# Inverse softmax sums spread on chip by two products, and layer 1's output projection moved behind its last value products

## The edit

- Layer 0, second 512 queries: the inverse sums no longer go through DRAM. VectorE builds three small tiles at the start of the expert stage, spreads the inverted 128x64 tile to 128x512 after its place in the row, TensorE sends it to the heads' rows by two products of 128x512 into PSUM (behind gate and up of chunk 2), and VectorE multiplies the heads by it (before chunk 3). The store, the two broadcast loads and GpSimd's multiplication of this half are gone; the first half keeps them. SyncE no longer waits for those loads before it loads the weights of chunk 8, and loads the rows of positions after the weights of chunk 14 and not before those of chunk 8.
- Layer 0's first projection product goes to the PSUM bank of the finished sums instead of a score slot, one block of scores later.
- Layer 1: the output projection, three products of which stood between the last scores, stands wholly behind the last value products; the last group of heads is divided in one go of 512 columns. Fewer idle products follow (4 for 14), and tiles 0 and 1 are normalised before tiles 2 and 3 are joined.
- Idle products are added around the first maxima of layer 1 (2 and 5), and two more before its own maxima and before its first transpose, which moves one step ahead.

```diff
-AT_FIRST_SUMS = 1
+AT_FIRST_SUMS = 2
-BUSY_BEFORE_TURN, BUSY_BEFORE_MAXIMA = (8, 2), (5, 2)
+BUSY_BEFORE_TURN, BUSY_BEFORE_MAXIMA = (8, 4), (5, 4)
+AT_POSITIONS = 14
...
 def retired_by(layer, i):
-    return ({0: 2, 1: 2} if layer == 0 else {1: 2, 2: 2, 0: 1}).get(i)
+    return {1: 2, 2: 2, 0: 1}.get(i) if layer else None
...
 def projections_of(layer, k, n):
-    if k != len(tasks_of(layer)) - 1:
+    if layer or k != len(tasks_of(layer)) - 1:
         return []
...
-    return {6: [("P", k, 1), ("P", k, 2)], 7: [("P", k, 3)]}.get(n, [])
+    return []
...
         if s[0] == "V" and s[2] == len(blocks_of(layer, qc)) - 1:
             outs.append(("O", s[1]))
-            if layer == 1 and s[1] == len(tasks) - 1:
-                c.step(("P", s[1], 0))
...
-    order.insert(order.index(("F", 0)) + 2, ("T", 0))
+    order.insert(order.index(("F", 0)) + 2 - layer, ("T", 0))
...
         if layer:
+            keep_busy(nc, t, 2, 2)
             t["first_maxima"].scores(pe, 8)
+            keep_busy(nc, t, 2, 5)
             t["first_maxima"].scores(pe, 9)
...
-        self.pieces = [(0, 0, 4), (0, 2, 5), (1, 0, 6), (1, 2, 5)] if layer == 0 else [(0, s, 3 + s) for s in range(CT)]
+        self.pieces = [(0, 0, 6), (0, 2, 5), (1, 0, 6), (1, 2, 5)] if layer == 0 else [(0, s, 3 + s) for s in range(CT)]
...
+    def make_spreaders(self, dve):
+        nc, t = self.nc, self.t
+        spare = t["heads"][:, 3]
+        groups, heads = spare[:, 0:P // NH], spare[:, P // NH:P // NH + NH]
+        t["den_group"], t["den_spread"], t["head_rows"] = groups, t["heads"][:, 2], spare[:, C // 2:C].rearrange("p (c m) -> p c m", c=DC)
+        ident = t["ident"][:]
+        nc.vector.reduce_sum(groups, ident.rearrange("p (h a) -> p a h", h=NH), axis=AX_X)
+        dve.wait_ge(t["vector_linked"], linked(t, nc.vector.reduce_sum(heads, ident.rearrange("p (h a) -> p h a", h=NH), axis=AX_X)))
+        made = nc.vector.tensor_copy(t["head_rows"].rearrange("p c (h d) -> p (c h) d", d=HD),
+                                     heads.rearrange("p (h o) -> p h o", o=1).to_broadcast([P, NH, HD]))
+        dve.wait_ge(t["vector_linked"], linked(t, made))
+
+    def spread(self, dve):
+        nc, t = self.nc, self.t
+        den, width = t["den"][:, 1], t["den"].shape[-1]
+        dve.wait_ge(self.den_loaded, 16 * 2)
+        dve.wait_ge(t["vector_linked"], linked(t, nc.vector.reciprocal(den, den)))
+        nc.vector.tensor_tensor(t["den_spread"].rearrange("p (a t) -> p a t", t=width),
+                                den.rearrange("p (o t) -> p o t", o=1).to_broadcast([P, C // width, width]),
+                                t["den_group"].rearrange("p (a o) -> p a o", o=1).to_broadcast([P, C // width, width]),
+                                ALU.mult).then_inc(self.spread_made, 1)
+
+    def broadcast(self, pe):
+        nc, t = self.nc, self.t
+        pe.wait_ge(self.spread_made, 1)
+        for c in range(DC):
+            nc.tensor.matmul(t["psum"][:, 3 + c, :], t["head_rows"][:, c], t["den_spread"], start=True, stop=True,
+                             skip_group_check=True).then_inc(self.broadcast_made, 1)
+
+    def scale_from_psum(self, dve):
+        nc, t = self.nc, self.t
+        headsT = t["headsT"]
+        for k, (_, qc) in enumerate(self.tasks):
+            if qc == 1:
+                dve.wait_ge(self.sums_arrived[k % 2], 16 * GH * (k // 2 + 1))
+        for c in range(DC):
+            dve.wait_ge(self.broadcast_made, c + 1)
+            nc.vector.tensor_tensor(headsT[:, 1, c], headsT[:, 1, c], t["psum"][:, 3 + c, :], ALU.mult).then_inc(self.scaled, 1)
...
         if layer == 0 and i == 0:
+            pe.wait_ge(self.heads_left, len(self.tasks) - 1)
...
     def last_product(self, pe, i):
-        pe.wait_ge(self.scaled, NG + i)
+        pe.wait_ge(self.scaled, NG)
...
         for f in range(FIRST_IN_FLIGHT, slots):
-            if f == FIRST_IN_FLIGHT + 4:
-                t["position_rows"](sp)
-                sp.wait_ge(out0.inverse_loaded, 16 * DC * 2)
             load(sp, f)
...
+            if f == AT_POSITIONS:
+                t["position_rows"](sp)
 
     def gpsimd(pool):
         out0.root(pool, 1)
-        out0.scale(pool, 1)
...
     def vector(dve):
+        out0.make_spreaders(dve)
...
             if f == AT_INVERT:
-                out0.invert(dve, 1)
+                out0.spread(dve)
+            if f == AT_INVERT + 2:
+                out0.scale_from_psum(dve)
...
+            if f == AT_INVERT + 1:
+                out0.broadcast(pe)
             if f == AT_PRODUCT:
                 for i in (2, 3):
                     out0.product(pe, i)
...
     def vector(dve):
-        for g in range(NG - 1):
+        for g in range(NG):
             out1.divide(dve, g, slice(0, C))
-        for k in range(tiles):
-            out1.divide(dve, NG - 1, slice(k * P, (k + 1) * P))
...
         join_out(0)
         moments(0)
+        normalise(0)
         join_out(1)
-        normalise(0)
         moments(1)
...
     def tensor(pe):
-        for k in range(tiles):
-            out1.last_product(pe, k)
         pe.wait_ge(t["scores_free1"], t["units1"])
-        keep_busy(nc, t, 2, 14)
+        for u in range(pairs):
+            for k in range(2 * u, 2 * u + 2):
+                out1.product(pe, k)
+            for k in range(2 * u, 2 * u + 2):
+                out1.last_product(pe, k)
+        keep_busy(nc, t, 2, 4)
```

More of the change, by code:

```diff
@@ L1385, in __init__ @@
         if layer == 0:
-            self.den_loaded, self.inverted, self.inverse_stored, self.inverse_loaded = (sem(f"o{layer}_{name}") for name in (
-                "den_loaded", "inverted", "inverse_stored", "inverse_loaded"))
+            (self.den_loaded, self.inverted, self.inverse_stored, self.inverse_loaded, self.spread_made,
+             self.broadcast_made) = (sem(f"o{layer}_{name}") for name in (
+                 "den_loaded", "inverted", "inverse_stored", "inverse_loaded", "spread_made", "broadcast_made"))
         self.residual = t["x_own"] if layer else t["x"]
@@ L1472, in product @@
         if layer == 0 and i == 0:
+            pe.wait_ge(self.heads_left, len(self.tasks) - 1)
             pe.wait_ge(t["pool_chain"], t["prepared"])
-        if layer and i == 1:
+        if layer and i == 0:
             pe.wait_ge(t["heads_centred"], 1)
```

## The program it belongs to

```python
x = L0_attn_x                                          # (4, 1024, 256)
x = x + ln(attn0(ln(x), w_qkv, b_qkv, w_out, b_out))   # causal, 16 heads of 16
x = x + ln(experts(ln(x), topk_idx, topk_weight, gate, up, down))   # 16 experts, 256 tokens routed
x = x + ln(attn1(ln(x), w_qkv, b_qkv, w_proj, b_proj)) # causal with ALiBi bias
x = x + ln(binary_linear(ln(x), weight, bias))
# attn: softmax(q k^T) v, divided by the sum of the exponentials, then the output projection
```

## The kernel as it stood

| what | value |
|---|---|
| times of three runs | 382.74, 401.78 and 403.55 us (median 401.78) |
| profiled execution, its own time | 382.9 us |
| its span, slowest core (core 7) | 381.1 us (cores 376.2 to 381.1) |
| mean granted TensorE clock, core 7 | 0.979 |
| busy on core 7: PE, DVE, ACT, POOL | 347.5, 249.3, 165.4, 66.9 us |

### Its profile

One profiled execution on the slowest core, in us unless ns is written; L12 is line 12 of the kernel. 1 busy time (PEld: TensorE's weight loads), 2 busy tenths in 40 slices (PEclk: granted clock), 3 DMA queues, 4 the chain that ended last, 5 costly groups with the idle time before them and its releaser, 6 DMA issues.

```text
span 381.1 us, 6710 instructions; the slowest of 8 cores (376.2 to 381.1 us)
## 1 busy us (share of the span) xinstructions
PE 347.5 (91%) x2696; PEld 198.6 (52%) x2696; DVE 249.3 (65%) x440; ACT 165.4 (43%) x236; POOL 66.9 (18%) x115
## 2 busy tenths in 40 slices
PE   8999998999899899799949999999997899998984
PEld 3463644544334343337838887658665344444643
DVE  3478699888898986043712882455767888896082
ACT  1444403665666657865100113321332066668422
POOL 8204750132201003423121020000100000000032
PEclk9999999999999999999987999999999799999998
DMA  6325000010000722002867990000002000000001
GB/s 166 96 60 173 2 2 3 4 31 17 22 2 3 200 67 75 7 10 71 176 123 198 243 295 2 1 2 0 0 2 55 3 2 3 2 2 5 2 0 55
DMA packets 19420, 20.78 MB, mean 55 GB/s; under 512 B 4605, under 2 KB 14909, under 8 KB 19390
## 3 DMA queue, kind: packets, MB, share of 16 engines
q1 hardware_dynamic: 17726, 18.20, 18.6%
q0 software_dynamic: 1664, 2.17, 2.4%
HBM read 17.91 MB, written 0.67 MB: 49 GB/s over the span
## 4 chain that ended last, share of the span: by engine, by line
PE 70%; DVE 11%; ACT 9%; issue 5%; DMA 2%; POOL 2%; POOLq 0%; SPq 0%; DVEq 0%; ACTq 0%
PE psum L1222 12%; PE psum L1720 8%; ACT prob L1248 7%; PE psum L1209 7%; PE psum L982 6%; PE psum L1182 5%; DVE tops L1271 5%; PE psum L1144 5%; PE psum L999 4%; PE psum L1031 4%; PE psum L1732 4%; PE psum L483 4%; PE psum L1498 4%; DMA inverses<-den 2%; PE psum L1154 1%
## 5 line engine op out<-in xcount | busy, mean ns | idle before, releaser
L1248 ACT ACTIVATE prob<-psum 128x1024 f32<-128x1024 f32 (+3 forms) x128 | 110.1, 892 | 79.3 <-PE psum L1209 77.9
L1271 DVE TENSOR_REDUCE tops<-psum 128x2 f32<-128x1024 f32 (+3 forms) x110 | 121.6, 1144 | 16.9 <-PE psum L1182 16.4
L1222 PE MATMUL psum<-prob,val 128*32 128x512 f32 (+7 forms) x640 | 61.8, 465 | 1.0 <-ACT prob L1248 0.9
L1209 PE MATMUL psum<-qT,kT 64*128 64x512 f32 (+7 forms) x320 | 55.8, 388 | 2.5 <-DVE tops L1271 1.5
L1182 PE MATMUL psum<-kT,qT 64*128 64x512 f32 (+3 forms) x264 | 50.5, 407 | 1.4 <-ACT prob L1248 1.3
L1621 ACT ACTIVATE prob<-psum 128x256 f32<-128x256 f32 x22 | 8.5, 384 | 64.3 <-PE psum L1720 64.3
L524 POOL TENSOR_SCALAR shifted<-moments 128x2 f32<-128x2 f32 (+1 forms) x18 | 4.0, 221 | 179.5 <-ACT scratch L510 95.6
L1209 PEld LDWEIGHTS psum<-qT,kT 64*128 64x128 f32 x320 | 28.1, 189 | 12.7 <-DVE tops L1271 7.1
L1311 POOL DMA_DIRECT2D norm<-heads x32 | 15.9, 504 | 89.6 <-ACT heads L1257 89.4
L1182 PEld LDWEIGHTS psum<-kT,qT 64*128 64x128 f32 x264 | 23.7, 190 | 11.9 <-ACT prob L1248 5.9
L982 PE MATMUL psum<-normT,w_qkv 128*128 128x512 f32 (+2 forms) x80 | 28.1, 480 | 1.4 <-ACT normT L887 0.7
(11 more groups left out here) (131 smaller groups left out, 437.6 us busy)
## 6 DMA issues: line engine op xcount, KB each, us to landing
prob<-in_w_in SPq DMA_DIRECT2D x14, 256.0 KB, 5.0
prob<-in_w_down SPq DMA_DIRECT2D x14, 128.0 KB, 5.0
w_qkv<-in_w_in SPq DMA_DIRECT2D x6, 256.0 KB, 5.1
norm<-heads POOLq DMA_DIRECT2D x32, 32.0 KB, 1.8
scratch<-in_w_down SPq DMA_DIRECT2D x8, 128.0 KB, 5.5
normT<-inverses POOLq DMA_DIRECT2D x4, 256.0 KB, 5.7
w_qkv<-in_w_qkv SPq DMA_DIRECT2D x1, 768.0 KB
x<-in_x SPq DMA_DIRECT2D x2, 256.0 KB, 3.3
```

The costliest lines, as they stand in the source:

```text
L1209: last = nc.tensor.matmul(psum[:, slot_bank(s) + half, (a - a0) * (q1 - q0):(a - a0 + 1) * (q1 - q0)], kT[halves[half], g, a, kb * P:(kb + ...
L1222: last = nc.tensor.matmul(accs[h * VW:(h + 1) * VW, k % 2, q0 - qc * C:C], val[:, g, kb, h * VW:(h + 1) * VW], prob[:, v % PROBS, h // 2, ...
L1248: nc.scalar.activation(prob[:, v % PROBS, a0:a0 + per, :, 0:q1 - q0].rearrange("p a h q -> p h a q"), psum[:, slot_bank(s):slot_bank(s) + ...
L1271: nc.vector.reduce_max(tops[:, k, 0 if masked else 1, :, a0:a0 + per, j], psum[:, slot_bank(s):slot_bank(s) + 2, 0:per * keys] .rearrange( ...
```

## Timing with the edit

Faster: a run takes 2.8% less time than it did.

| what | before | after |
|---|---|---|
| times | 382.74 and 383.56 us | 372.15 to 372.59 us (4 runs, median 372.41) |
| profiled span, slowest core | 381.1 us (core 7) | 370.4 us (core 3; cores 368.0 to 370.4) |
| mean granted clock of that core | 0.979 | 0.993 |
| PE, DVE, ACT, POOL busy | 347.5, 249.3, 165.4, 66.9 us | 344.5, 250.0, 165.4, 62.4 us |

Ratio of the times 0.9719, 95% interval 0.9696 to 0.9743: the change made the kernel faster by 2.8%. The two other times of before, 401.78 and 403.55 us, fell in a slower state of the chip and are in no ratio here.

A forecast was written before the change was run, and what follows sets the result against it. The prediction took TensorE to bound most of the expert stage. Its terms, 6.0 us net there plus smaller gains, summed to 8.9 us from 382.74 us; as some might fail it took 8.2 off: 374.5 us, range 370.5 to 379.0.

The forecast's parts named there:

- The stop and the clock behind it: Expert stage, chunk 6: TensorE's 5.38 us stop and about 2.8 us lost at lower clock go, about 8.2 us.
- The two added products of 512 columns: Expert stage: two float32 products added on TensorE's path cost 1.7 us, as eight records of 256 columns took 1.73 us.
- 0.5 us off for VectorE's added work: Expert stage: VectorE gets some 2 us more where it is nearly full, so 0.5 us is taken off the gain.
- No wait for DMA: Expert stage: weights start sooner and GpSimd's broadcast loads are gone, so no wait for DMA is expected.
- End of layer 0's attention: Layer 0's last scores keep their third slot: 0.4 us gained.
- Start of layer 1's attention: TensorE ran at clock 0.50 through the first maxima; idle products probably hold the clock, 1.3 us gained, partly spent on them.
- End of the kernel: End of layer 1: value products end about 4 us sooner, projection at about 365.2 instead of 366.9; with joins 1.2 us gained.
- The way to be slower that the prediction named: Added VectorE work holds back gate and up products, clock falls, end projection lies bare: about 385 us; chance of slower 0.04.

## Looking back

### Why the prediction was right on the main cause and too small

The main cause of the outcome is that TensorE no longer stops inside the expert stage. There it waited for the inverse softmax sums to come back through DRAM, at chunk 6. With the broadcast on chip alone the kernel took 378.37 us, a ratio of 0.987 to before, which is 5.0 of the 10.7 us; with the rows of positions moved as well, the traces of the slowest cores show 8.16 us taken away and 1.72 us added there, 6.4 us net. The forecast of 374.5 us was 2.1 us above the measured 372.41 us; its terms fared so:

- **The stop and the clock behind it, forecast 8.2 us: right, measured 8.16 us.** Before, the products of chunk 6 waited 5.38 us for a store, a broadcast load and GpSimd's multiplication in sequence, and then ran for a time at half clock. The second part was seen by itself: with 22 idle products in the wait and nothing else changed, the clock behind it was 1.00 in place of 0.52, the products took 3.9 in place of 6.67 us and the kernel was 2.8 us faster. The 5.38 us were those of the slowest core: the whole stretch from the first transposes of the expert stage to chunk 7 took 27.7 to 31.4 us on the eight cores before and 25.0 us on every core after. On the store's length the profile and the Trainium skill differ: the Trainium skill (DMA: Bandwidth & Descriptors, section "Anatomy of one DMA") puts a DMA from GpSimd at about 2.0 us plus its bytes at 436 GB/s, an estimate of 2.1 us for these 32 KB; the chain of before has 7.36 us between its issue and its landing, with weights in flight, and the measurement decides.
- **The two added products of 512 columns, forecast 1.7 us: right, 1.72 us on the chain.** The estimate from the time of eight records of 256 columns held.
- **0.5 us off for VectorE's added work: wrong, nothing was lost.** From 174.4 to 196.9 us the chain shows TensorE at work without a wait.
- **No wait for DMA: right only because the rows of positions moved too.** Left ahead of the weights of chunk 8, with the rest of the broadcast in place, their 16 loads kept SyncE issuing for some 11 us, and on the slowest core the lead at chunk 10 was 5.5 us and not the 6.5 us of chunk 7. The prediction had named only the earlier weights and the absent broadcast loads as reasons.
- **End of layer 0's attention, forecast 0.4 us: this is the term that failed, it was 2.79 us.** The prediction priced only the third PSUM slot that the last scores keep, and put the later place of the first projection product at nothing. With the slot taken away again but the product left one block later, 2.25 of the 2.79 us remained; the slot was worth 0.54 us. Before, the product waited 1.99 us for ScalarE to read the slot just filled, and the gap went on to ScalarE (1.78 us without scores). The wait stood in the trace of before, at 161.05 us. The changed order fills the same wait with value products and scores.
- **Start of layer 1's attention, forecast 1.3 us: right, 1.44 us on the chain.** With the idle products and the earlier transpose undone together the kernel took 373.52 us, 1.1 us more than after (the intervals overlap), and the clock was at 0.50 again.
- **End of the kernel, forecast 1.2 us: wrong, 0.03 us.** The step that was worked out held: counted from layer 1's first scores, the last value products ended 4.1 us sooner (4 forecast) and the output projection, moved behind them, 1.64 us sooner (1.7 forecast). This is read from the traces; no run undid this part alone. What follows the projection took 15.8 in place of 14.2 us on the slowest core and gave the gain back. 1.0 us of it is the clock: fewer idle products follow, and it fell to its lower level on five of eight cores; with fourteen idle products it held on all, and the stretch took 14.8 us on seven cores. The rest is the new order on VectorE, which joins tiles 2 and 3 behind the normalisations of tiles 0 and 1: with the old order as well it took 14.0 to 14.2 us on every core. For all of this the sum took off only the 0.5 us between its 1.7 and its 1.2 us, for the joins, and nothing for the clock.
- **The sum.** The terms made 8.9 us, of which 8.2 us were forecast, a ratio of about 0.978; measured is 0.9719 (0.9696 to 0.9743). The 2.4 us missing at layer 0's end and the 0.5 us kept for VectorE outweigh the 1.2 us that the end of the kernel did not bring, and the 0.7 us kept back as caution had no row behind it.

The way to be slower that the prediction named, VectorE holding back the chunks, did not come about at all.

That the lower clock follows a wait, and is no slower memory or a slower product, fits the Trainium skill (TensorE: Matmul & The Clock Gate, Part 1), which says the array runs at 1.2 GHz after idling and at 2.4 GHz once busy. This case agrees: the same eight records took 1.73 us at full clock and 3.41 us at a granted clock of 0.50, after the wait of 5.38 us.

### What to carry to other kernels

Price a wait of TensorE with the clock behind it: here 5.4 us of standing cost 2.8 us more on the slowest core, and with idle products in the wait the products behind it were back at full clock. When an instruction moves in a planned order, look in the trace of before at what it waited for where it stood; here that was the reader of the slot just filled, and a later place was worth 2.25 us, another slot 0.54 us. And when a stage is made to end sooner, follow the chain to the end of the kernel: what came behind it here lost idle products and changed its order, and gave 1.6 us back.

### What the runs showed of the hardware that was not expected

The lower clock is not tied to one place. In the kernel after, core 7 met it at 296 to 300 us, cores 0, 2, 3, 4 and 6 near 356 to 362 us, and cores 1 and 5 nowhere before their work was done; these two ended at 368.0 and 368.3 us, the slowest at 370.4. When idle products closed the late place, cores 2 and 4 met it at 294 to 300 us, and the slowest core was again at 370.4 us. So a metric of the slowest of eight cores shows a cure for one such place only when the others are cured too.

SyncE's issue of small transfers has a price of its own: 0.56 and 0.78 us a piece for the two kinds of position rows, against 0.43 us for a load of weights. In that time no weights are asked for.
